# The gathered attention of a two-layer block: plain fp32 operands in place of split ones, scores in row halves, values as the stationary operand

**Profiler page.** How to read it: one execution, slowest core, us unless ns; L and a number is a source line. 1 busy time by engine, 2 the same in 40 slices (tenths; PEclk the granted TensorE clock), 3 DMA queues, 4 the chain that set the end, 5 groups by cost and what they waited for, 6 DMA issues and landing times. The chain is left out here.

```text
span 4880.6 us, 76833 instructions
## 1 busy us (share of the span) xinstructions
PE 4339.8 (89%) x27192; PEld 2672.7 (55%) x27192; DVE 3103.3 (64%) x6175; ACT 2532.9 (52%) x5407; POOL 1289.9 (26%) x1367
## 2 busy tenths in 40 slices
PE   3799999999999999999999999999998529999998
PEld 1355555555555555555555555555554318888887
DVE  3566666666666666666666666666663466766665
ACT  0355555555555555555555555555566524444443
POOL 1022222222222222222222222222222114344433
PEclk8899999999999999999999999999999759999998
DMA  3222222121222212122211222211110011222221
GB/s 108 75 64 70 72 62 66 62 62 62 69 67 66 65 62 62 62 65 74 62 62 62 68 70 68 66 62 62 59 39 14 15 38 64 65 73 76 73 65 61
DMA packets 192662, 307.38 MB, mean 63 GB/s; under 512 B 40416, under 2 KB 80288, under 8 KB 192288
## 3 DMA queue, kind: packets, MB, share of 16 engines
q1 hardware_dynamic: 192288, 302.48, 19.8%
HBM read 182.52 MB, written 117.70 MB: 62 GB/s over the span
## 5 line engine op out<-in xcount | busy, mean ns | idle before, releaser
L695 DVE TENSOR_REDUCE nmax<-PS 128x2 f32<-128x1024 f32 x1024 | 1252.3, 1223 | 705.8 <-PE PS L950 705.4
L584 ACT ACTIVATE probs<-PS 128x1024 f32<-128x1024 f32 x1024 | 1048.0, 1023 | 565.8 <-PE PS L937 562.3
L531 POOL TENSOR_TENSOR pl_own<-pl_own,recl 128x768 f32<-128x768 f32 x192 | 281.5, 1466 | 1183.2 <-DVE recl L757 1183.2
L937 PE MATMUL PS<-qs,ks 50*128 50x512 f32 x2048 | 517.5, 502 | 28.8 <-ACT probs L584 25.8
L804 PE MATMUL PS<-probs,vx 128*17 128x512 f32 x4096 | 540.8, 600 | 0.0
L950 PE MATMUL PS<-ks,qs 48*128 48x512 f32 x2048 | 441.7, 426 | 65.2 <-DVE nmax L695 47.0
L563 ACT ACTIVATE pl_own<-PS,nml 128x256 f32<-128x256 f32 (+1 forms) x768 | 337.1, 450 | 111.0 <-DVE nml L706 64.5
L937 PEld LDWEIGHTS PS<-qs,ks 50*128 50x128 f32 x2048 | 192.4, 185 | 362.8 <-issue 255.5
L912 PE MATMUL PS<-qk,vl 128*64 128x256 f32 (+3 forms) x2560 | 229.0, 325 | 95.7 <-ACT qk L624 95.4
L912 PEld LDWEIGHTS PS<-qk,vl 128*64 128x64 f32 x2560 | 190.5, 139 | 216.8 <-ACT qk L624 192.3
L205 PE MATMUL PS<-xlT,wl 128*128 128x512 f32 x512 | 224.7, 439 | 68.1 <-DVE xlT L763 68.1
(11 more groups left out here) (232 smaller groups left out, 8977.0 us busy)
## 6 DMA issues: line engine op xcount, KB each, us to landing
parts_d<-parts SPq DMA_DIRECT2D x256, 256.0 KB, 2.0
qs<-parts_d SPq DMA_DIRECT2D x768, 64.0 KB, 2.2
ks<-parts_d SPq DMA_DIRECT2D x768, 64.0 KB, 2.2
xT_s<-in_xT_dram SPq DMA_DIRECT2D x32, 512.0 KB, 3.7
xn<-in_x_dram SPq DMA_DIRECT2D x32, 512.0 KB, 3.8
norm_d<-xn SPq DMA_DIRECT2D x32, 512.0 KB, 2.6
light_d<-x SPq DMA_DIRECT2D x32, 512.0 KB, 3.2
norm<-norm_d SPq DMA_DIRECT2D x32, 512.0 KB, 4.9
```

The source lines that it names most:

```text
L531: nc.gpsimd.tensor_tensor(wide, wide, recl[:, h, 0:3].rearrange("p (j a) -> p j a", a=1) .broadcast_to([P, 3, 2 * P]), ALU.mult).then_inc( ...
L584: nc.scalar.activation(probs[:, 2 * (n % 3):2 * (n % 3) + 2, :], PS[:, 2:4, :], ACT.Exp).then_inc(s_p, 1)
L695: nc.vector.reduce_max(top[:, u // 2 % 4, u % 2, :], PS[:, 0:2, :], AX.X, negate=True).then_inc(s_max, 1)
L937: ins = nc.tensor.matmul(PS[:, 2 + a, :], ks[par][rows, slot, t * P:(t + 1) * P], qs[par][rows, slot, :], start=True, stop=True)
```

**Old kernel.**

| | before |
| --- | --- |
| time, median of 3 runs | 4892.42 us |
| the profiled execution | 4882.3 us, span 4880.6 us |
| PE busy | 4339.8 us (89%) |
| DVE busy | 3103.3 us (64%) |
| ACT busy | 2532.9 us (52%) |
| POOL busy | 1289.9 us (26%) |
| 3600 to 3900 us | the granted clock falls from 1.00 to 0.70 |
| 3900 to 4000 us | PE busy 27.71 us, granted clock 0.60 |
| 4000 to 4100 us | PE busy 74.27 us, granted clock 0.86 |
| 4500 to 4850 us | PE busy 333.00 us, granted clock 0.99 |

**Task.**

```python
def heavy_attn(xq, ctx, scores_kv, gamma, Wq, Wkv, Wout, null_kv):   # H = 8 heads, DH = 64
    q = (_rms(xq, gamma) @ Wq.T).reshape(b, -1, H, DH).transpose(0, 2, 1, 3)
    kv = (_rms(ctx, gamma) @ Wkv.T).reshape(b, -1, H, 2 * DH).transpose(0, 2, 1, 3)
    k, v = (kv[..., :DH], kv[..., DH:])
    v = v * scores_kv[:, None, :, None]
    k = jnp.concatenate([nk, k], axis=2)      # one null key and one null value
    v = jnp.concatenate([nv, v], axis=2)
    attn = jax.nn.softmax(jnp.einsum('bhid,bhjd->bhij', q, k) * SCALE, axis=-1)
    o = jnp.einsum('bhij,bhjd->bhid', attn, v)
    return o.transpose(0, 2, 1, 3).reshape(b, -1, H * DH) @ Wout.T
sq, iq = route(x, rt_q, 128)                  # top-k after 50 normalisation turns
skv, ikv = route(x, rt_kv, 256)
heavy = heavy_attn(x[br, iq], x[br, ikv], skv, ...) * sq[..., None]
out = jnp.broadcast_to(null_q[None, None, :], (b, n, d)).at[br, iq].set(heavy) + light
x = _layernorm(x + out)
```

**Change tried.** All operands of the gathered attention become plain fp32, with one matmul where there were two or three; the high and low copies on ScalarE, VectorE and GpSimd go. The scores of two heads are issued together, one on the upper and one on the lower 64 rows of TensorE. In "O" the values are the stationary operand and the transposed probabilities move; two heads write the two halves of the partitions, so the result is already transposed and "oT" goes. ScalarE sums the probabilities while it makes them; VectorE divides them before the transposes, ahead of the other work of a step. The null value enters the output projection as a fifth product ("nT" transposes its probabilities). Heads 4 to 7 of a sequence are in part finished in the next phase, and the last normalisation moves from VectorE to ScalarE. The setup of the split weights goes too, and one small product of the null values takes its place (not shown).

```diff
 HEAVY_TILES = (
-    ("ga 0 gather", "S 0 heads", "S 1 heads", "skv 0 gather", "ga 1 gather", "T 0 heads", "S 2 heads"),
-    ("T 1 heads", "S 3 heads", "O 0 heads", "oT 0 final"),
-    ("T 2 heads", "S 4 heads", "q 0 gather", "O 1 heads", "hv 0 final"),
-    ("T 3 heads", "S 5 heads", "k 0 gather", "O 2 heads"),
-    ("T 4 heads", "S 6 heads", "sc 0 final", "O 3 heads", "sc 1 final"),
-    ("T 5 heads", "S 7 heads", "k 1 gather", "O 4 heads"),
-    ("T 6 heads", "v 0 gather", "O 5 heads"),
-    ("T 7 heads", "O 6 heads", "v 1 gather", "O 7 heads"),
+    ("S 0 heads", "S 1 heads", "ga 0 gather", "O 2 final"),
+    ("T 3 final", "nT 0 final", "skv 0 gather", "ga 1 gather"),
+    ("S 2 heads", "S 3 heads", "O 3 final", "q 0 gather"),
+    ("T 0 heads", "k 0 gather", "hv 0 final"),
+    ("S 4 heads", "S 5 heads", "O 0 heads", "sc 0 final"),
+    ("T 1 heads", "sc 1 final", "k 1 gather"),
+    ("S 6 heads", "S 7 heads", "O 1 heads", "v 0 gather"),
+    ("T 2 heads", "v 1 gather"),
 )
-HEAVY_TAKEN_BY = {"S": BY_ACT, "T": BY_ACT, "O": BY_DVE, "ga": BY_DVE, "skv": BY_DVE, "q": BY_DVE, "k": BY_DVE,
-                  "v": BY_ACT, "oT": BY_DVE, "hv": BY_DVE, "sc": BY_DVE}
-HEAVY_SPLIT = ("ga", "q", "k", "oT", "hv")
+HEAVY_TAKEN_BY = {"S": BY_ACT, "T": BY_ACT, "nT": BY_ACT, "ga": BY_ACT, "k": BY_ACT, "v": BY_ACT,
+                  "O": BY_DVE, "skv": BY_DVE, "q": BY_DVE, "hv": BY_DVE, "sc": BY_DVE}
...
-                                if "gather" in has:
-                                    pool.wait_ge(h_full, full(f, "ga", 1))
-                                pool.wait_ge(h_norm[par], 16 * (before(f, "onehot", par) + 1))
-                                nc.gpsimd.tensor_copy(nsplit[:, HI, :, :], norm[:, par, :, :]).then_inc(h_nhi, 1)
-                                pool.wait_ge(h_nhi, before(f, "onehot") + 1)
-                                nc.gpsimd.tensor_tensor(nsplit[:, LO, :, :], norm[:, par, :, :], nsplit[:, HI, :, :],
-                                                        ALU.subtract).then_inc(h_split, 1)
...
-                                            act.wait_ge(*taken(f - 1, "O", n + 4))
-                                        ins = nc.scalar.activation(ph[:, n % 4, :], b[:, 0:NKV + 1], ACT.Exp, bias=nmh[:, n:n + 1])
+                                            act.wait_ge(h_full, full(f - 1, "T", 2) if n < 2 else full(f, "T", 3))
+                                        ins = nc.scalar.activation(ph[:, n % 4, :], b[:, 0:NKV + 1], ACT.Exp, bias=nmh[:, n:n + 1],
+                                                                   accum_out=sumh[:, n:n + 1])
...
+                                        ins = nc.scalar.activation(vh[:, 1 - par, n, :], b, ACT.Copy, scale=skv[:, n:n + 1])
                                     ins.then_inc(h_act, 1)
+                                if "final" in has and m == 7:
+                                    act.wait_ge(h_nmr, before(f, "final") + 1)
+                                    if before(f, "final", par):
+                                        act.wait_ge(h_out[par], 16 * before(f, "final", par))
+                                    for t in range(T):
+                                        nc.scalar.activation(outb[:, par, t, :], sums[:, t, :], ACT.Identity, bias=nmr[:, t:t + 1],
+                                                             scale=sc2[:, 1, t:t + 1]).then_inc(h_y, 1)
...
+                        def divide(j, f, of):
+
+                            g, pair, slots = f - (j == 3), slice(2 * j, 2 * j + 2), 2 * (j % 2)
+                            dve.wait_ge(*taken(g, "S", 2 * j + 1))
+                            link(nc.vector.reciprocal(rech[:, pair], sumh[:, pair]))
+                            for r in range(2):
+                                nc.vector.tensor_scalar(ph[:, slots + r, 0:NKV], ph[:, slots + r, 0:NKV],
+                                                        rech[:, 2 * j + r:2 * j + r + 1], None, ALU.mult).then_inc(h_div, 1)
+                            if had(g, "final"):
+                                dve.wait_ge(h_full, full(g - 1, "nT", 0))
+                            nc.vector.tensor_tensor(pn[:, of, pair], ph[:, slots:slots + 2, NKV:NKV + 1].rearrange("p h a -> p (h a)"),
+                                                    rech[:, pair], ALU.mult).then_inc(h_div, 1)
 
                         for f, (p, par, has) in enumerate(phases):
                             for m in range(H2):
...
+                                        dve.wait_ge(h_full, full(f, "S", n))
+                                        nc.vector.reduce_max(nmh[:, n:n + 1], bank(f, "S", n)[:, 0:NKV + 1], AX.X, negate=True).then_inc(h_max, 1)
+                                if m == 0 and "final" in has:
+                                    divide(3, f, 1 - par)
+                                if m in (2, 4, 6) and "heads" in has:
+                                    divide(m // 2 - 1, f, par)
                                 for kind, n in heavy_tiles(m, has):
                                     b = bank(f, kind, n)
...
                                             pe.wait_ge(*taken(f - 1, "q"))
                                             pe.wait_ge(*taken(f - 1, "k", 1))
-                                        r = D2 * (n % 2)
-                                        ins = product(b[:, 0:NKV + 2], lambda part: qh[r:r + D2, par, part, n // 2, :],
-                                                      lambda part: kh[r:r + D2, par, part, n // 2, :], True, True)
+                                        into = (b, bank(f, kind, n + 1))
+                                        for r in range(2):
+                                            nc.tensor.matmul(into[r][:, 0:NKV + 1], qh[D2 * r:D2 * r + D2, par, n // 2, :],
+                                                             kh[D2 * r:D2 * r + D2, par, n // 2, :], start=True, stop=True).then_inc(h_full, 1)
+                                        continue
                                     elif kind == "T":
-                                        pe.wait_ge(*taken(f, "S", n))
-                                        for s in range(2):
-                                            ins = nc.tensor.transpose(b[:, s * P:(s + 1) * P], ph[:, n % 4, s * P:(s + 1) * P], ident[:, :])
+                                        pe.wait_ge(h_div, 3 * (4 * before(f, "final" if n == 3 else "heads") + n + 1))
+                                        for i in range(4):
+                                            h, s = 2 * (n % 2) + i // 2, i % 2
+                                            ins = nc.tensor.transpose(b[:, i * P:(i + 1) * P], ph[:, h, s * P:(s + 1) * P], ident[:, :])
+                                    elif kind == "nT":
+                                        ins = nc.tensor.transpose(b[:, 0:NQ], pn[:, 1 - par, :], ident[:, :])
                                     elif kind == "O":
-                                        pe.wait_ge(*taken(f, "T", n))
+                                        pe.wait_ge(*taken(f - (n == 2), "T", n))
                                         if n == 0 and had(f, "gather"):
                                             pe.wait_ge(*taken(f - 1, "v", 1))
+                                        of = 1 - par if n >= 2 else par
                                         for s in range(2):
-                                            ins = nc.tensor.matmul(b[:, 0:W2H], pTh[:, n % 4, s * P:(s + 1) * P],
-                                                                   vh[:, par, s, n, :], start=s == 0, stop=s == 1)
+                                            for r in range(2):
+                                                h = 2 * n + r
+                                                ins = nc.tensor.matmul(b[D2 * r:D2 * r + D2, 0:NQ], vh[:, of, s, D2 * h:D2 * (h + 1)],
+                                                                       pTh[:, n % 2, (2 * r + s) * P:(2 * r + s + 1) * P],
+                                                                       start=s == 0, stop=s == 1, skip_group_check=True)
                                     elif kind == "ga":
                                         if n == 0 and had(f, "onehot"):
                                             pe.wait_ge(h_oh, 2 * T * before(f, "onehot"))
-                                            pe.wait_ge(h_split, before(f, "onehot"))
-                                        for part in (LO, HI):
-                                            for t in range(T):
-                                                ins = nc.tensor.matmul(b[:, 0:NSEL], nsplit[:, part, t, n * P:(n + 1) * P], oh[:, t, :],
-                                                                       start=(part, t) == (LO, 0), stop=(part, t) == (HI, T - 1))
+                                            pe.wait_ge(h_norm[1 - par], 16 * before(f, "onehot", 1 - par))
+                                        for t in range(T):
```

(84 more changed lines are left out.)

143 lines of the change are left out of this document (49 added, 94 removed).

**Estimate beforehand.** TensorE was taken to set the pace: net 3.4 us more per phase less 1 us of waits leaves 2.4 us in 31 phases, 75 us, less 15 for filling and draining: 4952 us, between 4912 and 4998.

**Effect.** Slower: a run takes 2.6% more time than it did.

The changed kernel took 5018.59 us (median of 4 runs, 5013.46 to 5022.89) against 4889.16 us for the kernel before (4 runs, 4885.37 to 4897.87): a ratio of 1.0262, 95% interval 1.0243 to 1.0281. It is 129 us slower; the forecast was 60 us slower, and the time lies above its range.

A forecast was written before the change was run, and what follows sets the result against it.

The forecast's parts named there:

- The products: TensorE, per phase: plain fp32 products add about 6.2 us, paired halves and dropped transposes give back 2.8, net 3.4 us more.
- The scores on row halves: Scores on TensorE: one head took 0.55 us, a pair should take about 0.68, so 4.4 us become 2.7 per phase.
- The waits: TensorE stands 1.8 us a phase; fewer short waits and tiles released sooner by lighter engines give 1 us back.
- The clock: Gathered attention: TensorE's times were taken at full clock, with no term for a falling clock.
- Filling and draining: Ends of the phase pipeline: shorter without the split and without division at the end, giving back 15 us.
- The strongest way to the other side: Split-copy chain holds phases more than TensorE's passes, halves overlap fully: phase 25.5 us, time 4870 us; faster 0.06.

**Why the prediction was wrong.**

The forecast had the direction and the bottleneck right, and about half of the size. The main cause of the 129 us is that two products, the gather and the row scores, became plain fp32 ones. They had needed two fast fp32r matmuls each, because their one-hot side is exact. Put alone into the kernel before, they took it from 4886.75 to 5012.14 us (ratio 1.0254, 1.0233 to 1.0275), and the whole change has a ratio of 1.0262. The gather alone is 73 us of it; the row scores bring a little time of their own and, with it, a clock that falls. The step of the forecast that failed most is the clock, which it left at full speed: its fall cost 40.6 us, and without it the time would have been about 4978 us, inside the range. The terms for the waits and for filling the pipeline had the wrong sign.

**The products (about right).** Times from start to start in one phase at full clock, us (a phase runs from one start of the row scores to the next):

| product | before | after | change | forecast |
| --- | --- | --- | --- | --- |
| gather | 3.04 | 5.54 | +2.50 | +2.5 |
| row scores | 0.92 | 1.70 | +0.78 | +0.9 |
| k | 3.06 | 3.55 | +0.49 | +0.5 |
| v | 2.94 | 3.63 | +0.69 | +0.7 |
| output projection, after with the null value's product | 1.52 | 2.25 | +0.73 | +0.7 |
| scatter | 1.15 | 2.00 | +0.85 | +0.8 |
| scores of eight heads | 3.88 | 2.53 | -1.35 | -1.7 |
| product with the values | 3.36 | 2.42 | -0.94 | -0.8 |
| transposes of the output | 0.44 | none | -0.44 | -0.3 |
| transposes of the probabilities | 2.47 | 1.91 | -0.56 | none |
| all, with q (1.89) | 24.67 | 27.42 | +2.75 | +3.4 |

A plain fp32 product took nearly four times as long for the same columns as one fp32r matmul: four plain products of 384 columns take 2.76 us, 0.69 us each, where eight fp32r ones took 1.5 us, 0.19 us each. The page FP8 and Floating Point Precision of the Trainium skill, section TensorE Precision Notes, gives true fp32 four passes; the trace agrees, with a ratio of 3.7. Where there had been three parts the plain product cost 16 to 23% more. The scores on row halves ran two at a time, 0.63 us for a pair of heads where one head took 0.49 in the mean; the forecast had taken 0.55 for one. The forecast had 3.4 us more work a phase (its terms add up to 3.3), and 2.75 was measured: 19 us less in 29 phases. That hid a part of the misses below, which is luck.

**The waits (wrong).** The forecast took 1.8 us for the time that TensorE stood in a phase and expected 1 of it back. It had stood only 1.20 us (its own rows give 19.21 us idle in 15.4 phases, 1.25 us each), and it now stands 1.42. The waits for ScalarE went, and two for the early division came. A term of -1 that came out as +0.2 is some 35 us in 29 phases. The first of the two waits, 0.72 us, comes from a meeting of two engines that the forecast did not look at: the division reads and writes SBUF and runs while GpSimd builds the next base, and two of its instructions that take 0.62 us elsewhere in the phase took 2.97 us, ending 0.15 us behind GpSimd. The Trainium skill, page SBUF — State Buffer, section Who interferes with whom, has VectorE's double-port modes and GpSimd share a port pair that one of them holds for its whole instruction; the durations here agree. The second wait, 0.70 us, stands behind a division of the short length.

**The clock (missed).** The forecast had full clock throughout. In 22 of 29 phases TensorE fell to 1.2 GHz right behind the row scores and the gather's second half took 4.52 us instead of 2.83, 40.6 us in all. In this kernel it is the row scores' doing: with them back in their short form (0.9 us) it showed no fall and took 4956.66 us; with 32 columns streamed in the same 1.7 us it showed nine and took 4991.91 us; put ahead of the transposes, with the wait there gone, none and 4958.19 us. By the profile TensorE was busy all through the stretch, with 16 records of one column. The page TensorE: Matmul & The Clock Gate of the Trainium skill, section What's actually happening, has the clock follow how busy TensorE has been lately. The busy time of the profile alone does not bear that out: it is full, 2.00 of 2.00 us, ahead of the fall, and the last wait before that is one of 0.72 us. Shown is that the clock hangs on this product, in the old order as in the new one, and on what it streams. Not shown is the exact condition. In the changed kernel seven phases of the same instructions kept the full clock. The same stretch let the clock fall 18 times in the old order, with no wait right ahead of it, and never once when it stood ahead of the transposes. And with the gather and the row scores both back in their short forms the clock fell in 21 phases, behind a wait of 1.9 us. When in time the stretch comes may decide between them; no run here separates that from its neighbours.

**Filling and draining (wrong).** It was to give back 15 us; it took 4.6 us more, all of it in the filling. The draining took 67.7 us in both kernels, though the old one spent its last 37 us at a granted clock of 0.50 and the new one its last 38 us at 0.69 to 0.85.

**The strongest way to the other side** was that the chain through the split copies holds the phases. With the gather's split and its copy gone and only its passes added, the old kernel slowed by 2.37 us a phase, so it did not.

What stays open is how much the rest of the change is worth by itself. In the table it saves 0.53 us of product time a phase, but in a kernel that did not show. With the two products put back the changed kernel took 4979.91 us, 91 us above the kernel before: with the gather short, nothing hides the division that waits for GpSimd. TensorE's waits were 86.4 us in 29 phases, and the clock fell behind them, which cost about another 50 us. So the costs of the two halves of the change do not add up (125 and 91 us, and 129 together). A kernel with those two products back and GpSimd's work moved away from the division was not run.

**What to carry to other kernels.**

Count the parts that a split product really needs before replacing it by plain fp32: here the plain product cost 16 to 23% more than three parts and 74 to 85% more than two, and a product of one column took as long as one of 32 (1.70 us in both). A row of tiny matmuls keeps TensorE busy by the profile and can still cost the clock of the big product behind it. So compare the same product's duration from phase to phase, shorten the row first (that took all falls away here, with no other change of order), and try other places for it, as no rule for a safe place came out of these runs. Work of VectorE that reads and writes SBUF and that TensorE waits for must not overlap GpSimd's long instructions.

**What the runs showed of the hardware.**

The clock of TensorE fell within a stretch that the profile counts as fully busy: 2.00 of 2.00 us ahead of the fall. With a stretch of tiny matmuls of the same 1.7 to 1.8 us, the number of falls was 22 of 29 phases in the changed kernel, 9 with 32 columns in place of one, 0 with the stretch ahead of the transposes, and 18 in the old order. Phases of the same instructions fell and did not fall within one execution, in one kernel at regular distances (three phases, then seven without).

Two in-place multiplications by a column of scalars (128x256 fp32) took 0.62 us with GpSimd idle, and 0.62 us too beside a GpSimd instruction on 128x4 elements. They took 2.96 us when the second of them met GpSimd's addition of 128x1024 elements (2.35 us), ending 0.15 us behind it. The one-hot comparisons, which run when GpSimd is idle, held their 0.28 and 0.35 us.

Putting two faster products back made the changed kernel slower than putting one back (4979.91 against 4956.66 us): a short product uncovers the wait that a long one had hidden.
